# Graph attention on eight cores: all heads' denominators in one PSUM bank, and the last stage in another order

## The chip, the cores and the metric

The kernel runs on the 8 cores of one Trainium2 chip. Each core works on its own 512 of the 4096 nodes, gets all of its inputs, and exchanges nothing with the others. The metric is the device time of the slowest core in microseconds. The engines are named as in the profile: PE is TensorE, DVE is VectorE, ACT is ScalarE, POOL is GpSimd, SP is the engine that issues the DMAs. PEld is the loading of a matmul's stationary operand, which overlaps PE.

## The reference

Two graph attention layers follow each other, both with a layer norm and a ReLU in front and the input added behind. Layer 0 has one head. Layer 1 is the one that the change touches. Cut to what matters:

```python
e = S1[rows[:, None], kidx] + S2[rows[None, :], kidx]      # one score per pair of nodes and head, 8 heads
e = jnp.where(valid, jax.nn.leaky_relu(e, negative_slope=NEG_SLOPE), 0.0)
attn = jax.nn.softmax(e, axis=1)                           # over the neighbours j
out = jnp.einsum('ijh,jhd->ihd', attn, Vh).reshape(n, h * d)
return out @ Pw + Pb
```

The softmax is computed as two sums over j for each head: the weighted values (the numerator, 64 features) and the weights alone (the denominator, one number per node i). They are divided at the end. `adj` holds only 0 and 1 here, so that two classes of edges (`kidx` 0 and 1) occur.

## The kernel before

The neighbours j are cut into 32 tiles of 128. For each class of edges, tile and head, DVE makes T, a 128x512 block of factors (line 1010, one instruction per head). ACT makes Ws, the tile's features scaled per head (line 632), and M, the mask of the class (lines 617 and 622). PE then multiplies both ways: `values` (line 1545) has the stationary operand Ws of 64 columns, so that two heads run side by side, and `weights` (line 1552) has a stationary operand of 32 equal columns `dd`, at column position 32 times the head's number in its group of four, so that four heads run side by side. Every fp32 matmul stands in the profile as two. `Q` is 0 for heads 0 to 3 and 1 for heads 4 to 7; each quad has three PSUM banks, two for the values and one for its denominators.

The work is in three segments: class 0 tiles 0 to 15, class 0 tiles 16 to 31, class 1 tiles 0 to 31 (64 tiles of work in all). They run from 230 us to the end. The order on PE is written out by hand: from the second segment on, `products_of_two` takes two tiles at a time, values first in one pair and weights first in the next, so that equal shapes follow each other over two pairs. T has four places, so DVE can be up to some tiles ahead of PE.

When a segment ends, ACT copies its PSUM banks to accS (line 646, `evacuate`, six banks). During the next segment PE takes them one at a time at the tiles of FIRST_TURNS or LATER_TURNS: the value banks are multiplied with the projection Wb (`projected`, line 1599, four matmuls of two halves), the two denominator banks are transposed (line 1612, four 128x128 transposes each). ACT and DVE merge the result into O (per node, head and feature) and den.

The last segment has its own end. The products of its last three tiles are cut into Q 0 and Q 1, so that quad 0's banks are complete earlier. Then, for each quad: ACT evacuates the denominators (line 646), PE transposes them (`last_dens`, line 1635), DVE runs thirteen small operations (lines 1173 to 1188) with an Exp on ACT in between (line 687) that give the factors fab, PE projects the values (line 1599), DVE multiplies them with fab out of PSUM (line 1192) and adds them over heads (lines 1197 to 1200). The old sums O are scaled on POOL (line 362, heads 0 to 3, then 4 and 5) and ACT (line 760, heads 6 and 7) and added over heads on PE by matmuls with the identity (`total`, line 1648). Line 1202 adds that to the result, and SP stores it.

Of the kernel before, what the change touches and what calls it, by code (L numbers as in the profile page):

```python
# [7 lines left out]
def graph_attention_share(nc, x, adj, W0, a0, QKV, a1, Pw, Pb, out):  # L8
# [25 lines left out]
    IB = CH // P  # L34
# [36 lines left out]
    OLD_P = (4, 6)  # L71
# [6 lines left out]
    with ctx:  # L78
# [3 lines left out]
        def sb(scope, name, shape, dt):  # L82
# [51 lines left out]
        sT = sb(ctx, "sT", [KH, CH], f32)  # L134
# [17 lines left out]
                    + (2 + US) * CH * 2 + 14 * IB * H * 4 + IB * F * 4)  # L152
# [3 lines left out]
        qkv = A0s[0:F + 1, :, 0:HD]  # L156
        spare = bt[:, :, :].rearrange("p t c -> p (t c)")
# [31 lines left out]
        accS = sb(l1, "accS", [P, 6, CH], f32)  # L189
# [10 lines left out]
        res = sb(l1, "res", [P, IB, F], f32)  # L200
        l1.close()
# [37 lines left out]
        fab_made, old_p, old_s = sem("fab_made"), sem("old_p"), sem("old_s")  # L239
        scaled, new_s, total_ps = sem("scaled"), sem("new_s"), sem("total_ps")  # L240
        den_done, den_tr, den_got, proj_ps = sem("den_done"), sem("den_tr"), sem("den_got"), sem("proj_ps")
# [27 lines left out]

        def turn(n, num, Q):  # L270

            first = n * NT - US
            return num * NQ + Q + 1 if num < first else first * NQ + Q * US + num - first + 1

# [28 lines left out]
        def _(sp):  # L303
# [22 lines left out]
            sp.dma_start(s_dram, sT[:, :]).then_inc(s_st, 16)  # L326
# [23 lines left out]
        @block.gpsimd  # L350
        def _(pool):
            nc.gpsimd.memset(identF[:, :], 0.0).then_inc(pool_id, 1)
            pool.wait_ge(pool_id, 1)
            nc.gpsimd.affine_select(out=identF[:, :], in_=identF[:, :], compare_op=ALU.not_equal, fill=1.0, base=0,
                                    pattern=[[-1, P]], channel_multiplier=1).then_inc(ident, 1)

            def program(kvals):
                segs = segments(kvals)
                pool.wait_ge(merged, 4 * (len(segs) - 2))
                for Q, (h0, h1) in enumerate(((0, OLD_P[0]), OLD_P)):  # L360
                    pool.wait_ge(fab_made, Q + 1)
                    nc.gpsimd.tensor_tensor(
                        O[:, :, h0:h1, :], O[:, :, h0:h1, :],
                        fab[:, 0, :].rearrange("p (b h) -> p b h", h=H)[:, :, h0:h1].unsqueeze(3)
                        .to_broadcast([P, IB, h1 - h0, F]), ALU.mult).then_inc(old_p, 1)
            both_paths(pool, program)
# [4 lines left out]
        def _(act):  # L371
# [165 lines left out]
            def own_out():  # L537
                act.wait_ge(own_ps, 1)
                nc.scalar.activation(sT[:, :], ps[0:KH, 6, :], ACT.Copy).then_inc(own_sb, 1)
# [50 lines left out]
            def program(kvals):  # L590
# [34 lines left out]
                def stage(S, jt, heads=range(H)):  # L625
# [3 lines left out]
                    for h in heads:  # L629
                        if h % 4 == 0 and num >= WS:  # L630
                            act.wait_ge(pe_quad, (num - WS) * NQ + h // 4 + 1)
# [5 lines left out]
                def evacuate(g, b):  # L637
                    if g == last_seg and b % 3 == 2:
                        act.wait_ge(den_done, b // 3 + 1)
                    elif g == last_seg:  # L640
                        act.wait_ge(pe_quad, (n * NT - US) * NQ + b // 3 + 1)
                    else:
                        act.wait_ge(pe_quad, (segs[g][0] * NT + segs[g][2] - 1) * NQ + b // 3 + 1)
                    if g > 0:
                        act.wait_ge(acc_tr, g * 6)
                    nc.scalar.activation(accS[:, b, :], ps[:, b, :], ACT.Copy).then_inc(acc_ev, 1)  # L646

                def transposed(g, b, turn):

                    act.wait_ge(acc_tr, g * 6 + turn + 1)  # L650
                    tr = ps[:, 6 + turn % 2, :].rearrange("p (b c) -> p b c", b=IB)
                    Q = b // 3
                    if b % 3 == 2:
                        if g >= 2:
                            act.wait_ge(scaled, g)
                        nc.scalar.activation(
                            (den if g == 0 else denT)[:, :].rearrange("p (b h) -> p b h", h=H)[:, :, 4 * Q:4 * Q + 4],
                            tr.rearrange("p b (h r) -> p b h r", r=32)[:, :, :, 0], ACT.Copy).then_inc(accT_done, 1)
                        return
                    h = 4 * Q + 2 * (b % 3)  # L660
# [12 lines left out]
                def old_sums(g, h):  # L673

                    act.wait_ge(ab_done, g)
                    act.wait_ge(accT_done, 6)
# [6 lines left out]
                def factors(g, *halves):  # L683
                    act.wait_ge(ab_arg, g)
                    heads = slice(4 * halves[0], 4 * halves[0] + 4) if halves else slice(0, H)
                    dst, src = (a[:, :, :].rearrange("p m (b h) -> p m b h", h=H)[:, :, :, heads] for a in (ab, abarg))
                    nc.scalar.activation(dst, src, ACT.Exp).then_inc(ab_done, 1)
# [28 lines left out]
                for g, (S, j0, j1) in enumerate(segs):  # L716
# [3 lines left out]
                    for jt in range(j0, j1):  # L720
                        at = jt - j0
                        if S > 0 or jt > 0:
                            if g < last_seg or jt < NT - US:
                                stage(S, jt)
                            elif jt == NT - US:
                                stage(S, jt, range(4))
# [6 lines left out]
                        if g > 0 and at == 0:  # L733
                            for b in range(6):
# [12 lines left out]
                for Q in range(NQ):  # L747
                    for jt in range(NT - US, NT):
                        if Q > 0 or jt > NT - US:
                            stage(n - 1, jt, range(4 * Q, 4 * Q + 4))  # L750
                for Q in range(NQ):
                    for b in (2, 0, 1):
                        evacuate(last_seg, 3 * Q + b)
# [965 lines left out]
```

## Time and profile before

| | |
|---|---|
| median of 3 runs | 612.73 us (611.65 to 612.75) |
| profiled execution, span of its slowest core | 611.7 us |
| spans of the 8 cores | 608.1 to 611.7 us |
| busy PE, DVE, ACT, POOL | 583.2, 569.0, 430.6, 3.6 us |
| granted TensorE clock, mean of the core | 0.989 |
| DVE line 1010, three groups (512 instructions) | 347.5 us busy; one takes 0.744 to 0.745 us, the next starts before it ends |
| PE lines 1545 and 1552 | 233.5 and 123.5 us |

The span goes from the first to the last instruction of one execution on the slowest core. Busy shares are averages over stages: layer 0 up to 230 us waits in part for DMA, layer 1 has two engines, PE and DVE, that are both near 100%. Durations of matmuls are modelled, and matmuls that run side by side are each counted, so PE's pace is read from the starts of successive groups and from the chain.

### The profile page before, as it was taken

To read this page: it belongs to the slowest core of one execution; us is meant where nothing else is said; L and a number is where in the kernel's file an instruction comes from. 1 tells how busy PE (TensorE), PEld (TensorE's weight loads), DVE (VectorE), ACT (ScalarE), POOL (GpSimd) and SP (SyncE) were. 2 spreads that over 40 slices of the span, in tenths; PEclk is the share of its full clock that TensorE was granted. 3 is DMA by queue.
4 is the path that set the end of the run, shared out by engine and by line. 5 is a ranking of instruction groups with operands and counts; after the bars stand their busy time and mean duration, and the time that the engine had idled before them with its cause. 6 is when DMAs were issued, how large, how long until landed. Compare 5 with 4: busy or idle time off the path is not lost.

```text
span 611.7 us, 9583 instructions; the slowest of 8 cores (608.1 to 611.7 us)
## 1 busy us (share of the span) xinstructions
PE 583.2 (95%) x3533; PEld 199.2 (33%) x3533; DVE 569.0 (93%) x883; ACT 430.6 (70%) x944; POOL 3.6 (1%) x8
## 2 busy tenths in 40 slices
PE   4599999999999989988999899999999999999997
PEld 4334423223323223222333233333333333333325
DVE  6799888999998899999999999998999999999945
ACT  3879979979866759554768765955966769595512
POOL 0000000000000000000000000000000000000001
PEclk9799999999999999999999899999999999999999
DMA  8999999999999833000003000000000000000000
GB/s 245 299 339 338 334 334 343 344 341 344 341 314 325 293 138 138 1 2 1 1 1 139 1 0 2 1 2 1 1 1 1 1 1 2 1 1 1 2 1 12
DMA packets 11285, 76.25 MB, mean 125 GB/s; under 512 B 2073, under 2 KB 2073, under 8 KB 2658
## 3 DMA queue, kind: packets, MB, share of 16 engines
q1 hardware_dynamic: 11234, 75.59, 36.7%
q8 instruction: 30, 0.49, 0.3%
q14 instruction: 21, 0.17, 0.1%
HBM read 75.31 MB, written 0.28 MB: 124 GB/s over the span
## 4 chain that ended last, share of the span: by engine, by line
PE 69%; DVE 21%; issue 4%; DMA 4%; ACT 2%; POOL 0%; DVEq 0%; POOLq 0%; ACTq 0%
PE ps L1545 27%; PE ps L1345 15%; PE ps L1552 13%; DVE T L1010 9%; PE ps L1354 8%; DVE T0s L1010 4%; DMA raw<-in_adj 3%; DVE T L877 3%; DVE x_h L1010 2%; PE ps L1599 1%; PE ps L1375 1%; DMA x_h<-in_x 1%; PE ps L1215 1%; PE ps L1265 1%; ACT pos L382 1%
## 5 line engine op out<-in xcount | busy, mean ns | idle before, releaser
L1010 DVE SCALAR_TENSOR_TENSOR T<-R,th,M 128x512 f32<-128x512 f32 x272 | 183.4, 744 | 0.0
L877 DVE SCALAR_TENSOR_TENSOR T<-r,th,pos 128x1024 f32<-128x1024 f32 x128 | 158.2, 1278 | 13.3 <-PE ps L1354 7.0
L382 ACT ACTIVATE pos<-raw 128x2048 bf16<-128x2048 int32 x64 | 120.8, 1906 | 25.7 <-DMA raw<-in_adj 25.5
L632 ACT ACTIVATE Ws<-h,bt 128x64 f32<-128x64 f32 x512 | 128.9, 337 | 12.3 <-PE ps L1552 8.0
L1345 PE MATMUL ps<-T,wh 128*64 128x512 f32 x512 | 121.0, 608 | 5.7 <-DVE T L877 5.7
L1545 PE MATMUL ps<-T,Ws 128*64 128x512 f32 x544 | 124.2, 599 | 0.0
L1010 DVE SCALAR_TENSOR_TENSOR T0s<-R,th,M 128x512 f32<-128x512 f32 x136 | 93.9, 744 | 0.4 <-PE ps L1552 0.3
L622 ACT ACTIVATE M<-Mt,onesF 128x512 bf16<-128x512 bf16 x64 | 46.2, 722 | 46.7 <-DVE T L1010 24.2
L1010 DVE SCALAR_TENSOR_TENSOR x_h<-R,th,M 128x512 f32<-128x512 f32 x104 | 70.2, 745 | 3.0 <-ACT M L622 3.0
L1552 PE MATMUL ps<-T,bt 128*32 128x512 f32 x544 | 64.4, 595 | 3.7 <-DVE T L1010 3.7
L1354 PE MATMUL ps<-T,d0e 128*32 128x512 f32 x512 | 64.4, 606 | 1.0 <-DVE T L877 1.0
L1545 PEld LDWEIGHTS ps<-T,Ws 128*64 128x64 f32 x544 | 37.7, 137 | 81.7 <-issue 80.8
L1545 PE MATMUL ps<-T0s,Ws 128*64 128x512 f32 x272 | 62.1, 597 | 0.7 <-issue 0.6
L1345 PEld LDWEIGHTS ps<-T,wh 128*64 128x64 f32 x512 | 33.6, 137 | 77.5 <-issue 70.0
L1545 PE MATMUL ps<-x_h,Ws 128*64 128x512 f32 x208 | 47.2, 594 | 0.0
L617 ACT ACTIVATE Mt<-code,classneg 128x512 bf16<-128x512 int8 x64 | 45.4, 710 | 0.2 <-issue 0.2
L1552 PE MATMUL ps<-T0s,bt 128*32 128x512 f32 x272 | 33.1, 598 | 1.0 <-DVE T0s L1010 1.0
L1545 PEld LDWEIGHTS ps<-T0s,Ws 128*64 128x64 f32 x272 | 18.7, 136 | 37.1 <-issue 36.2
L1552 PEld LDWEIGHTS ps<-T,bt 128*32 128x32 f32 x544 | 16.1, 109 | 43.8 <-issue 42.5
L1552 PE MATMUL ps<-x_h,bt 128*32 128x512 f32 x208 | 26.0, 611 | 2.2 <-DVE x_h L1010 2.2
L646 ACT ACTIVATE accS<-ps 128x512 f32<-128x512 f32 x18 | 9.7, 598 | 22.8 <-PE ps L1552 13.4
L1545 PEld LDWEIGHTS ps<-x_h,Ws 128*64 128x64 f32 x208 | 14.6, 137 | 30.5 <-issue 30.5
(221 smaller groups left out, 336.0 us busy)
## 6 DMA issues: line engine op xcount, KB each, us to landing
raw<-in_adj SPq DMA_DIRECT2D x64, 1024.0 KB, 18.8
R<-row_scores SPq DMA_DIRECT2D x3, 2048.0 KB, 7.9
x_h<-in_x SPq DMA_DIRECT2D x2, 512.0 KB, 5.3
A0s<-in_qkv SPq DMA_DIRECT2D x1, 390.0 KB
bt<-in_a SPq DMA_DIRECT2D x1, 256.0 KB
row_scores<-sT SPq DMA_DIRECT2D x1, 144.0 KB
bt<-in_Pw SPq DMA_DIRECT2D x1, 128.0 KB
out<-res SPq DMA_DIRECT2D x1, 128.0 KB, 2.1
```

Source lines behind the costliest of these rows:

```text
L382: nc.scalar.activation(pos[:, u // 2 % PN, :, u % 2 * CH:(u % 2 + 1) * CH], raw[:, u % RS, :, :], ACT.Relu)\
L617: nc.scalar.activation(Mt[:, u, :], code[:, jt, :], ACT.Abs, bias=classneg[:, S:S + 1])\
L622: nc.scalar.activation(M[:, m, :], Mt[:, u, :], ACT.Relu, bias=onesF[:, 0:1], scale=-1.0)\
L632: w = nc.scalar.activation(Ws[:, u, h, :], h0[:, jt, :], ACT.Copy, scale=dd[:, jt, S * H + h:S * H + h + 1])
L646: nc.scalar.activation(accS[:, b, :], ps[:, b, :], ACT.Copy).then_inc(acc_ev, 1)
L877: nc.vector.scalar_tensor_tensor(out=T0[:, num % TS, :], in0=r0[:, p % 2, :], scalar=th0[:, jt:jt + 1], in1=pos[:, (p * NG1 + jt // UJ) % ...
L1010: p = nc.vector.scalar_tensor_tensor(out=T[u][:, h, :], in0=R[g % 2][:, h, :], scalar=th[:, jt, S * H + h:S * H + h + 1], in1=M[:, num % U ...
L1215: last = nc.tensor.transpose(ps[:, g, q * P:(q + 1) * P], h0[:, 8 * g + 2 * q:8 * g + 2 * q + 2, :].rearrange("p t f -> p (t f)"), identF[ ...
L1345: last = nc.tensor.matmul(ps[F * half:F * half + F, bank, :], W0e[:, jq * TG + e, :], moving(e, half), start=first and e == 0, stop=last_j ...
L1354: last = nc.tensor.matmul(ps[r:r + 32, bank + 1, :], d0e[:, jt:jt + 1].to_broadcast([P, 32]), moving(e, half), start=first, stop=last_jq, ...
L1545: last = nc.tensor.matmul(ps[p0:p0 + F, 3 * Q + hh // 2, :], Ws[:, w, h, :], T[u][:, h, :], start=(jt == j0), stop=(jt == j1 - 1))
L1552: last = nc.tensor.matmul(ps[32 * hh:32 * hh + 32, 3 * Q + 2, :], dd[:, jt, S * H + h:S * H + h + 1].to_broadcast([P, 32]), T[u][:, h, :], ...
```

## The change

Denominators: a zero-interleaved copy dz of the weights dd is made on POOL (one copy in each of two parts for class 0, one for class 1, after one memset). The stationary operand of `weights` is then a pair of adjacent columns of dz: (dd, 0) for heads 0 to 3, (0, dd) for heads 4 to 7. Head h and head h+4 thereby accumulate in rows 0 and 1 of the same 32 partitions of one bank. Five banks are evacuated per segment and four transposes are made instead of eight. The small buffer sT is moved onto A0s.

Last tiles: up to the third-last tile all go in pairs. Of the last two, all weights come first, then the values of quad 0, the transposes, and the rest of the values with the projections between.

End: one set of small operations for all eight heads; POOL scales heads 0 to 3 of O and adds them over heads in two more instructions; DVE scales heads 4 to 7, adds them, and takes the projections one after the other.

In the diff, the lines with `evacuate` are ACT's last ones, and those from `dve.wait_ge(accT_done` on stand behind DVE's small operations.

```diff
+    VALUE_BANK, DEN_BANK = (0, 1, 3, 4), 2
+    NB = 5
-    TURNS = (2, 5, 0, 1, 3, 4)
-    FIRST_TURNS, LATER_TURNS = (2, 3, 6, 8, 10, 12), (2, 3, 12, 15, 18, 21)
+    TURNS = (4, 0, 1, 2, 3)
+    FIRST_TURNS, LATER_TURNS = (2, 6, 8, 10, 12), (2, 12, 15, 18, 21)
...
+                def dz_copy(S, t0, t1):
+
+                    nc.gpsimd.tensor_copy(dz[:, S % 2, t0:t1, 1:HZ:2], dd[:, t0:t1, S * H:(S + 1) * H]).then_inc(dz_made, 1)
...
+                half = O[:, :, 0:4, :]
+                nc.gpsimd.tensor_tensor(half, half, by_head(fab[:, 0, :])[:, :, 0:4].unsqueeze(3)
+                                        .to_broadcast([P, IB, 4, F]), ALU.mult).then_inc(old_p, 1)
+                pool.wait_ge(old_p, 1)
+                nc.gpsimd.tensor_tensor(O[:, :, 0:2, :], O[:, :, 0:2, :], O[:, :, 2:4, :], ALU.add).then_inc(old_p, 1)
+                pool.wait_ge(old_p, 2)
+                nc.gpsimd.tensor_tensor(O[:, :, 0, :], O[:, :, 0, :], O[:, :, 1, :], ALU.add).then_inc(sum_p, 1)
...
+                evacuate(last_seg, NB - 1)
+                evacuate(last_seg, 0)
+                evacuate(last_seg, 1)
+                factors(last_seg)
+                evacuate(last_seg, 2)
+                evacuate(last_seg, 3)
...
+                dve.wait_ge(accT_done, last_seg * NB)
+                link(nc.vector.tensor_tensor(O[:, :, 4:8, :], O[:, :, 4:8, :],
+                                             fab0[:, :, 4:8].unsqueeze(3).to_broadcast([P, IB, 4, F]), ALU.mult))
+                added(4, 2)
+                added(4, 1)
+                projected(0)
+                projected(1)
+                link(nc.vector.tensor_tensor(res[:, :, :], O[:, :, 4, :], x1[:, :, :], ALU.add))
+                dve.wait_ge(sum_p, 1)
+                link(nc.vector.tensor_tensor(res[:, :, :], O[:, :, 0, :], res[:, :, :], ALU.add))
+                projected(2)
+                link(nc.vector.tensor_tensor(accT[:, :, 0, :], accT[:, :, 0, :], accT[:, :, 1, :], ALU.add))
+                link(nc.vector.tensor_tensor(res[:, :, :], accT[:, :, 0, :], res[:, :, :], ALU.add))
+                projected(3)
+                nc.vector.tensor_tensor(res[:, :, :], accT[:, :, 6, :], res[:, :, :], ALU.add).then_inc(fstep, 1)
...
                     def weights(Q):
+                        if jt == j0 and g > 0:
+                            pe.wait_ge(acc_ev, g * NB)
+                        pe.wait_ge(dz_made, 1 if g == 0 else S + 2)
                         for hh in range(4):
                             h = 4 * Q + hh
-                            last = nc.tensor.matmul(ps[32 * hh:32 * hh + 32, 3 * Q + 2, :],
-                                                    dd[:, jt, S * H + h:S * H + h + 1].to_broadcast([P, 32]),
-                                                    T[u][:, h, :], start=(jt == j0), stop=(jt == j1 - 1),
-                                                    tile_position=(0, 32 * hh))
+                            pair = dz[:, S % 2, jt, 2 * h + 1 - Q:2 * h + 3 - Q]
+                            last = nc.tensor.matmul(ps[32 * hh:32 * hh + 2, DEN_BANK, :], pair,
+                                                    T[u][:, h, :], start=(jt == j0 and Q == 0),
+                                                    stop=(jt == j1 - 1 and Q == 1), tile_position=(0, 32 * hh))
...
+                (ready0, values0, weights0), (ready1, values1, weights1) = tile(last_seg, NT - 2), tile(last_seg, NT - 1)
+                for ready, weights in ((ready0, weights0), (ready1, weights1)):
+                    for Q in range(NQ):
+                        ready(Q)
+                        weights(Q)
+                values0(0).then_inc(pe_quad, 1)
+                pe.wait_ge(acc_ev, last_seg * NB + 1)
+                pe.wait_ge(accT_done, last_seg * NB)
+                for i in range(IB):
+                    last = nc.tensor.transpose(ps[:, 6, i * P:(i + 1) * P], accS[:, NB - 1, i * P:(i + 1) * P], identF[:, :])
+                last.then_inc(den_tr, 1)
+                values1(0).then_inc(pe_quad, 1)
+                values0(1).then_inc(pe_quad, 1)
                 last_values(0)
                 last_values(1)
-                products(last_seg, NT - US + 2, 1)
...
+                values1(1).then_inc(pe_quad, 1)
                 last_values(2)
                 last_values(3)
...
```

`projected(v)` on DVE is one multiplication of 128x512 out of PSUM, and for v = 1 and 2 one addition of 128x512, for v = 3 one of 128x256. `added(h, parts)` adds heads h+parts and on to heads h and on: 128x512 for parts 2, 128x256 for parts 1. `link` makes the next instruction wait until this one is done.

## Rows read from the trace of the kernel before

**Rows 1.** Busy time in one stretch; columns are us, then PE, PEld, DVE, ACT, POOL.

```profile
346.00:591.00 245.00, 244.59 (x1484) 80.10 (x1488) 237.69 (x372) 164.79 (x516) 0.00 (x0) 0.99 0.00 1
```

**Rows 2.** The chain of waits from 346 us on: start us, us, what.

```profile
346.36 1.93 PE ps L1552 x8
...
355.96 1.02 PE ps L1612 x8
...
445.89 1.02 PE ps L1612 x8
...
460.93 13.88 PE ps L1545 x64
...
474.82 7.00 PE ps L1552 x64
...
570.30 10.45 PE ps L1545 x48
...
591.76 1.87 PE ps L1545 x8
```

**Rows 3.** Timeline of DVE: start us, us, engine, line, instruction.

```profile
362.05 5.37 DVE L1010 SCALAR_TENSOR_TENSOR x_h<-R,th,M 128x512 f32<-128x512 f32 x8
...
584.33 2.74 DVE L1010 SCALAR_TENSOR_TENSOR x_h<-R,th,M 128x512 f32<-128x512 f32 x4
```

**Rows 4.** Timeline of PE, one weights group in the middle.

```profile
369.11 1.90 PE L1552 MATMUL ps<-x_h,bt 128*32 128x512 f32 x16
```

**Rows 5.** Timeline of PE at the end.

```profile
593.56 0.66 PE L1635 MATMUL ps<-identF,accS 128*128 128x128 f32 x4
...
594.15 1.94 PE L1545 MATMUL ps<-T,Ws 128*64 128x512 f32 x8
...
597.01 2.05 PE L1599 MATMUL ps<-Wb,accS 128*128 128x128 f32 x16
...
601.85 0.66 PE L1635 MATMUL ps<-identF,accS 128*128 128x128 f32 x4
```

**Rows 6.** Timeline of DVE at the end.

```profile
594.32 0.17 DVE L1173 COPY denT<-ps 128x16 f32<-128x16 f32 x1 [7.25 <-PE ps L1635]
...
595.66 0.17 DVE L1181 TENSOR_TENSOR abarg<-tiny 128x16 f32<-128x16 f32 x1
...
596.13 0.18 DVE L1183 TENSOR_TENSOR den<-den,ab 128x16 f32<-128x16 f32 x1 [0.30 <-ACT ab L687]
...
596.92 0.17 DVE L1187 TENSOR_TENSOR fab<-ab,rden 128x16 f32<-128x16 f32 x1
...
597.01 0.17 DVE L1188 TENSOR_TENSOR fab<-ab,rden 128x16 f32<-128x16 f32 x1
...
605.51 1.29 DVE L1192 TENSOR_TENSOR accT<-ps,fab 128x512 f32<-128x512 f32 x2
...
606.83 0.69 DVE L1197 TENSOR_TENSOR accT<-accT 128x512 f32<-128x512 f32 x1
...
607.56 0.42 DVE L1199 TENSOR_TENSOR accT<-accT 128x256 f32<-128x256 f32 x1
...
608.67 0.42 DVE L1202 TENSOR_TENSOR res<-ps,res 128x256 f32<-128x256 f32 x1 [0.22 <-PE ps L1648]
```

**Rows 7.** Timeline of ACT at the end.

```profile
590.81 1.09 ACT L646 ACTIVATE accS<-ps 128x512 f32<-128x512 f32 x2 [1.25 <-PE ps L1545]
...
595.87 0.23 ACT L687 ACTIVATE ab<-abarg 128x32 f32<-128x32 f32 x1 [3.97 <-DVE abarg L1181]
```

**Rows 8.** Timeline of POOL at the end.

```profile
597.25 1.90 POOL L362 TENSOR_TENSOR O<-O,fab 128x1024 f32<-128x1024 f32 x1 [595.78 <-DVE fab L1187]
...
605.47 1.05 POOL L362 TENSOR_TENSOR O<-O,fab 128x512 f32<-128x512 f32 x1 [6.31 <-DVE fab L1187]
```

**Rows 9.** Weight loads by shape; busy us, mean ns.

```profile
L1552 PEld LDWEIGHTS ps<-T,bt 128*32 128x32 f32 x544 | 16.1, 109 | 43.8 <-issue 42.5 <-ACT Ws L632 0.6
...
L1298 PEld LDWEIGHTS ps<-bt 128*1 128x1 f32 x16 | 0.9, 83 | 0.8 <-issue 0.8
```

More of the change, by code:

```diff
@@ L156, in graph_attention_share @@
         qkv = A0s[0:F + 1, :, 0:HD]
+        sT = A0s[0:KH, 2, :]
         spare = bt[:, :, :].rearrange("p t c -> p (t c)")
@@ L681, in old_sums, with factors @@
                     w.then_inc(old_scaled, 1)
-                def factors(g, *halves):
+                def factors(g):
                     act.wait_ge(ab_arg, g)
-                    heads = slice(4 * halves[0], 4 * halves[0] + 4) if halves else slice(0, H)
-                    dst, src = (a[:, :, :].rearrange("p m (b h) -> p m b h", h=H)[:, :, :, heads] for a in (ab, abarg))
-                    nc.scalar.activation(dst, src, ACT.Exp).then_inc(ab_done, 1)
+                    nc.scalar.activation(ab[:, :, :], abarg[:, :, :], ACT.Exp).then_inc(ab_done, 1)
                 def wrap_up(jt):
@@ L733, in program @@
                         if g > 0 and at == 0:
-                            for b in range(6):
+                            for b in range(NB):
                                 evacuate(g - 1, b)
@@ L1148, in program @@
                         dve.wait_ge(tab_exp, 4)
-                    for jt in range(j0, j1 if g < last_seg else j1 - US):
+                    for jt in range(j0, j1):
                         if g == 0 and jt == 1:
@@ L1201, in program @@
-                dve.wait_ge(total_ps, 1)
-                nc.vector.tensor_tensor(res[:, :, :], ps[:, 0, 0:IB * F].rearrange("p (b f) -> p b f", f=F), res[:, :, :],
-                                        ALU.add).then_inc(fstep, 1)
+                pres, t1, t2, Lp = (by_head(tiny[:, m, :]) for m in range(4))
+                arg0, arg1 = (by_head(abarg[:, m, :]) for m in range(2))
+                ab0, ab1 = (by_head(ab[:, m, :]) for m in range(2))
+                fab0, fab1 = (by_head(fab[:, m, :]) for m in range(2))
@@ new lines, in program, with added @@
+                link(nc.vector.tensor_tensor(t2, denTA, ab1, ALU.mult))
+                link(nc.vector.tensor_tensor(denA, denA, t2, ALU.add))
+                link(nc.vector.reciprocal(rdenA, denA))
+                nc.vector.tensor_tensor(fab0, ab0, rdenA, ALU.mult).then_inc(fab_made, 1)
+                link(nc.vector.tensor_tensor(fab1, ab1, rdenA, ALU.mult))
+                def added(h, parts):
+                    link(nc.vector.tensor_tensor(O[:, :, h:h + parts, :], O[:, :, h:h + parts, :],
+                                                 O[:, :, h + parts:h + 2 * parts, :], ALU.add))
@@ L1639, in last_values @@
-                def last_values(m):
-                    pe.wait_ge(acc_ev, last_seg * 6 + (2, 3, 5, 6)[m])
-                    if m == 3:
-                        pe.wait_ge(den_got, 1)
-                    projected((2, 7, 5, 6)[m], (0, 1, 3, 4)[m]).then_inc(proj_ps, 1)
-                def total(h):
-                    return nc.tensor.matmul(ps[:, 0, 0:IB * F], identF[:, :], O[:, :, h, :], start=(h == 0), stop=(h == H - 1))
-                for jt in range(NT - US, NT):
-                    products(last_seg, jt, 0)
@@ L1665, in program @@
-                for h in range(*OLD_P):
-                    total(h)
-                for h in range(OLD_P[1], H):
-                    pe.wait_ge(old_s, (h - OLD_P[1] + 1) * IB)
-                    last = total(h)
-                last.then_inc(total_ps, 1)
             both_paths(pe, program)
```

231 lines of the change are left out of this document (93 added, 138 removed).

## The prediction

> **What bounds the kernel now.** I read the busy times by stretch first, then the chain of waits, then the timelines of single engines. From 346 to 591 us PE is busy 244.6 of 245 us and DVE 237.7 [rows 1]. Both look full, so the chain has to decide. Its last wait of PE on DVE in layer 1 is the one before the group at 346.36; from there every piece up to 594 us is PE's, without a gap [rows 2]. So a microsecond taken off PE after 346 us comes off the end, as long as DVE stays ahead; one taken off DVE or ACT there does not.
>
> How far ahead is DVE? The tile x_h that DVE finishes at 362.05 + 5.37 = 367.42 is used by the weights group that starts at 369.11 [rows 3, 4]. Its first half is DVE's 2.65 us earlier and is used at once; the second half, 8 instructions later (0.87 us), at 369.98, so the slack is some 2.5 us. Later PE falls behind by the projections. DVE's last tile is done at 587.07 [rows 3].
>
> Behind 591 us the views to read are the timelines of the end. What ends there is a path through two rounds: denominators of quad 0, then those of quad 1. The second round's transposes start at 601.85 [rows 5], and DVE's last addition ends at 608.67 + 0.42 = 609.09 [rows 6]. The store and its landing stand behind it, unchanged by the edit.
>
> **The pace of PE.** 64 values instructions take 13.88 us and 64 weights instructions 7.00 [rows 2]. That is 0.217 and 0.109 us each, with some 0.14 us for each change of shape inside (8 values alone take 1.87, of which 8 x 0.217 = 1.73 are pace, rows 2). The denominators' operand shrinks from 32 columns to 2, but it is T of 512 columns that streams, so I take the weights at the same pace.
>
> **Part 1, the middle.** Two groups of eight transposes stand in the chain, 1.02 us each, at 355.96 and 445.89 [rows 2]. Four remain. The same four between values cost 594.15 - 593.56 = 0.59 us [rows 5]. Saved: 2 x (1.02 - 0.59) = 0.86 us, both behind 346 us. The 2.5 us of slack above covers 0.43 at the first place; by the second place PE is further behind. I count all 0.86; the bounds are 0 (if DVE is late after all) and 0.86.
>
> Loading a weight of one column takes 83 ns where 32 columns take 109 [rows 9]. In steady flow the load is hidden. Only behind a change of shape can it stand on the path, at most 15 times behind 346 us by the layout of pairs, so the bounds are 0 and 15 x 0.026 = 0.4 us. I take 0, since the chain shows no loads.
>
> The added waits on dz_made are met long before, and the 7.00 us group of 64 weights consists of 32 with waits in front of each quad and 32 without, at one pace; cost 0. At a segment's start values wait for two or four banks instead of three or six, and the weights for all five, four values groups later; cost 0. ACT evacuates one bank less, which is off the path. The memset of dz is done while the first loads run. The three copies on POOL deliver to PE well before it needs them. What they might do to DVE is under the rivals. sT on A0s moves no instruction.
>
> **Part 2, the last tiles.** I run the new order from 570.30, where before 48 values stood [rows 2]. With the pair 28, 29 now complete there are 64 values: 570.30 + 13.88 = 584.18. Then the weights of tiles 28 to 31, 64 instructions: 591.18. Tile 31 is needed from 589.4 on and DVE is done at 587.07 [rows 3]. Values of quad 0, tile 30: + 1.87 = 593.05. ACT has the denominators copied by 591.9. Transposes: 593.64. DVE's copy of them started 0.76 us behind their start [rows 5, 6], so now at 593.81. The small operations up to abarg took 594.32 to 595.83 [rows 6]; 32 columns for 16 add about 0.1 us, so abarg is there at 595.42.
>
> Here the order on ACT matters. ACT copies banks 0 and 1 in front of the Exp. They wait for the values of quad 0, tile 31: 593.64 + 1.87 = 595.51. The copies take 1.09 us [rows 7]: 596.65. So Exp starts at 596.68, not 595.45, and costs 1.2 us by that. DVE resumed 0.26 us behind the start of Exp [rows 6, 7]: 596.94. From there to the end of fab0 it was 597.09 - 596.13 = 0.96 [rows 6], + 0.08 for the width: 597.98, and fab1 ends at 598.07.
>
> PE meanwhile: values of quad 0 (tile 31) and quad 1 (tile 30), 3.6 us, to 597.24; two projections, 2.05 [rows 5], to 599.3; values to 601.2; ACT copies bank 3 by 601.8; the third projection is there at about 602.9.
>
> **Part 3, DVE's last run.** Durations: 128x512 out of PSUM 1.29 / 2 = 0.65; 128x512 in SBUF 0.69; 128x256 0.42 [rows 6]. With 0.04 between linked operations (607.52 to 607.56, rows 6): 0.69, 0.73, 0.47. For 128x1024 the step from 256 to 512 columns (0.27) is taken twice more: 1.22 + 0.04 = 1.26. The list: scale O 1.26, two additions 0.73 + 0.47 = 2.46. Projection 0: 0.69 = 3.15. Projection 1: 0.69 + 0.73 = 4.57. Two additions to res: 0.94 = 5.51. Projection 2: 0.69 + 0.73, then 0.47 + 0.47 = 7.87. Projection 3: 0.69 + 0.47 + 0.43 = 9.46.
>
> So DVE ends at 598.07 + 9.46 = 607.53, against 609.09: 1.56 us earlier. It is DVE alone that bounds this run: the third projection is wanted at 598.07 + 5.51 = 603.58 and is there 0.7 us before. POOL scales 1024 columns in 1.90 and 512 in 1.05 [rows 8]; a start 0.16 us behind fab0, + 1.90, + 1.05 for the addition of 512, + 0.63 for that of 256 by the same slope, and 0.1 between, give sum_p at 601.9. It is wanted at 598.07 + 5.04 = 603.1. What left the path is the second round: its transposes, 13 small operations and Exp, and the matmuls of `total`.
>
> **Sum.** 0.86 + 1.56 = 2.42 us. The sum is made in one execution with a span of 611.7 us; the median of the runs is 612.73, 1.0 more, and I take the difference off the median: 610.3 us.
>
> **Rivals.**
>
> A. *POOL and DVE get in each other's way.* New is that POOL reads two tensors of SBUF while DVE does the same. Before, they ran together only at 605.47, and DVE's operand was in PSUM: 0.65 us each, undisturbed [rows 6, 8]. At 597.25 POOL ran while DVE was mostly idle. So no row shows the case. If the two take turns by whole instructions, DVE's scaling (1.26), POOL's (1.90), DVE's addition (0.73), POOL's (1.05), DVE's, and POOL's last against a PSUM operation, DVE loses 1.90 + 1.05 = 2.95 us, or 3.58 if POOL comes first. That decides: above 2.4 us the whole gain is gone. The three copies on POOL meet DVE's line 1010 or 877, which read two SBUF tensors as well, in front of 346 us, where DVE is the bound. By POOL's slope their 128, 128 and 256 columns are 0.4, 0.4 and 0.6 us at most. The time is 610.3 + 3.3 = 613.6, up to 615.3 with the copies. For it: both instructions are ready within 0.1 us of each other at fab0, so they will meet. Against it: nothing in the trace; POOL's 1.90 us for 1024 columns leaves room on any shared path.
> A page of the Trainium skill, "SBUF — State Buffer", section "Who interferes with whom", states this rule: a DVE instruction with two SBUF inputs contends with a GpSimd instruction that reads SBUF, and whoever issues first holds the port for the whole instruction. No row here shows it or speaks against it.
>
> B. *The same in part:* DVE loses about half, 1.5 us, because some of POOL's work falls beside PSUM operations or the sharing is finer. 611.8 us.
>
> C. *The 0.86 us of the middle is lost* to DVE, since DVE's tile of 8 instructions takes 5.37 us [rows 3] and PE's (13.88 + 7.00) / 4 = 5.22 [rows 2]. Then only the end counts: 611.2 us. Against it: 2.5 us of slack.
>
> D. *The two-column operands don't run side by side.* If four heads ran in sequence, weights would cost 7.0 us more per four tiles' 7.00 three times over, 5.25 us a tile, over 300 us in all. No row shows two columns in four positions; for it to pack speaks that the position is given as before.
>
> **How the numbers follow.** Forecast 0.42, own range 609.4 to 611.3 (0.4 us of weight loads on one side; small operations or a late third projection on the other). A 0.30, B 0.17, C 0.08, D 0.03. What a measurement can tell from no change is 0.2%, 1.2 us: faster is below 611.5, slower above 613.95. Forecast and C give 0.48 faster, B 0.06, together 0.54 or so. Slower is D and four tenths of A: 0.15. The rest, 0.31, is the same. The range goes from 609.3 to 614.0: it leaves out the top of A, D, and a little below.
>
> **What would show it.** Two groups of four transposes of about 0.6 us for eight of 1.02. Weights at 7.00 per 64. No gap of PE from about 346 on. Exp behind the copies of banks 0 and 1. DVE's run behind fab1 at 9.5 us: if the additions of 128x512 show more than 0.69 us, or gaps stand in front of them while POOL is busy, it is A or B. Line 1010 above 0.745 us at the three copies is A's other half. If the third projection is what DVE waits for, part 2 is wrong.

## The result, and the profile after

The changed kernel takes 622.9 us (median of 4 runs, 622.56 to 624.07), the kernel before 612.67 on the same chip: a ratio of 1.0173, 95% interval 1.0159 to 1.0187. It is 10.2 us slower where 2.4 us faster was forecast, and outside the range.

The page of the changed kernel, its line of busy times and two of its groups (columns as in the table of before: busy and mean ns, then the idle time in front and its releaser):

```profile
span 619.2 us, 9505 instructions; the slowest of 8 cores (616.6 to 619.2 us)
...
PE 576.9 (93%) x3505; PEld 189.0 (31%) x3505; DVE 573.2 (93%) x873; ACT 425.9 (69%) x930; POOL 38.1 (6%) x13
...
L374 POOL COPY dz<-bt 128x128 f32<-128x128 f32 (+1 forms) x3 | 31.4, 10487 | 313.0 <-ACT bt L629 313.0
...
L1578 PE MATMUL ps<-T0s,dz 128*2 128x512 f32 x272 | 34.3, 619 | 9.9 <-POOL dz L374 8.8
```

POOL is busy 38.1 us where it was 3.6, and 31.4 of these are three copies of 128x128 and 128x256 numbers. A weights group of PE waited 8.8 us for POOL. PE itself does less work than before (576.9 us against 583.2, with a part of it at half clock, below). The timeline of POOL (start us, us, engine, line, instruction):

```profile
226.78 0.68 POOL L374 COPY dz<-bt 128x128 f32<-128x128 f32 x1 [224.36 <-ACT bt L629]
316.13 30.73 POOL L374 COPY dz<-bt 128x128 f32<-128x128 f32 x2 [88.68 <-ACT bt L629]
603.69 1.90 POOL L390 TENSOR_TENSOR O<-O,fab 128x1024 f32<-128x1024 f32 x1 [256.83 <-DVE fab L1189]
605.67 2.12 POOL L393 TENSOR_TENSOR O<-O 128x512 f32<-128x512 f32 x1
607.87 1.05 POOL L395 TENSOR_TENSOR O<-O 128x256 f32<-128x256 f32 x1
```

The first copy takes 0.68 us. The second has the same shape and takes 30.35 of the 30.73 us of its line; the third, of 256 columns, takes 0.44. This is line 374 by its shortest, median and longest instruction (ns):

```profile
L374 POOL COPY dz<-bt x3: 437/675/30350, 226.8 to 346.4; 128x128 f32<-128x128 f32 x2, 128x256 f32<-128x256 f32 x1
```

So the 30.35 us cannot be the copy's own work. What happened around 346 us stands in the timelines of DVE and PE:

```profile
330.34 10.67 DVE L1025 SCALAR_TENSOR_TENSOR T<-R,th,M 128x512 f32<-128x512 f32 x16
340.94 5.37 DVE L1025 SCALAR_TENSOR_TENSOR x_h<-R,th,M 128x512 f32<-128x512 f32 x8
348.65 5.39 DVE L1025 SCALAR_TENSOR_TENSOR T0s<-R,th,M 128x512 f32<-128x512 f32 x8 [2.34 <-PE ps L1578]
```

```profile
333.84 3.95 PE L1567 MATMUL ps<-T,Ws 128*64 128x512 f32 x16
346.62 3.59 PE L1578 MATMUL ps<-T0s,dz 128*2 128x512 f32 x16 [8.83 <-POOL dz L374]
```

DVE runs line 1025 (line 1010 of before) without a pause from 315 to 346.3, then stops: all four places of T are full, and PE hasn't freed one. PE has stood still since 337.8, waiting for POOL's copy. And POOL's copy ends at 346.48, 0.17 us after DVE stopped. The three waits form a ring that only DVE's full buffers broke. The chain of waits shows what it cost (start us, us, what):

```profile
316.13 30.36 POOL dz L374
346.62 9.48 PE ps L1578 x64
...
363.71 7.02 PE ps L1567 x32
370.73 6.98 PE ps L1578 x64
```

The 64 weights instructions behind the gap take 9.48 us against 6.98 in the next such group, because the granted clock of TensorE was 0.50 of full speed at 346 to 347 us, the lower of its two levels, behind 8.8 us of idleness (columns as in [rows 1]; the clock is the third number from the end):

```profile
346.60:346.80 0.20, 0.17 (x4) 0.13 (x8) 0.00 (x0) 0.00 (x0) 0.20 (x1) 0.50 0.00 0
```

The values group behind the transposes starts at 363.71; the same group started at 356.99 before, the end of the 1.02 us of transposes that start at 355.96 [rows 2].

At the end, DVE's run behind the factors:

```profile
599.40 0.21 DVE L1175 COPY denT<-ps 128x32 f32<-128x32 f32 x1 [5.75 <-PE ps L1664]
...
603.52 0.18 DVE L1190 TENSOR_TENSOR fab<-ab,rden 128x32 f32<-128x32 f32 x1
603.74 2.93 DVE L1212 TENSOR_TENSOR O<-O,fab 128x1024 f32<-128x1024 f32 x1
606.71 2.50 DVE L1194 TENSOR_TENSOR O<-O 128x512 f32<-128x512 f32 x2
...
616.00 0.42 DVE L1225 TENSOR_TENSOR res<-accT,res 128x256 f32<-128x256 f32 x1
```

Its scaling of 128x1024 takes 2.93 us, and its two additions 2.50 instead of the 1.15 that two such additions took before [rows 6]. POOL's scaling above starts 0.05 us ahead of DVE's. Before, DVE's last addition started at 608.67 [rows 6].

### The profile page after: what moved, and what is told of

Same layout as the page of the kernel before. It is cut to its first block, busy times and chain, and to the rows that moved or that the text cites. A ratio compares the mean times of both kernels' runs of the same rounds, so it can differ in the third digit from the quotient of the medians.

```text
span 619.2 us, 9505 instructions; the slowest of 8 cores (616.6 to 619.2 us)
## 1 busy us (share of the span) xinstructions
PE 576.9 (93%) x3505; PEld 189.0 (31%) x3505; DVE 573.2 (93%) x873; ACT 425.9 (69%) x930; POOL 38.1 (6%) x13
## 4 chain that ended last, share of the span: by engine, by line
PE 70%; DVE 19%; POOL 5%; issue 3%; ACT 1%; DMA 1%; DVEq 0%; ACTq 0%
PE ps L1567 25%; PE ps L1367 16%; PE ps L1578 14%; PE ps L1376 8%; DVE T L1025 7%; POOL dz L374 5%; DVE T0s L1025 4%; DVE T L892 3%; PE ps L1616 1%; DMA x_h<-in_x 1%; PE ps L1247 1%; PE ps L1397 1%; PE ps L1237 1%; PE ps L1287 1%; PE ps L1428 0%
## 5 line engine op out<-in xcount | busy, mean ns | idle before, releaser
L1578 PE MATMUL ps<-T,dz 128*2 128x512 f32 x544 | 64.3, 598 | 3.8 <-issue 3.8
L374 POOL COPY dz<-bt 128x128 f32<-128x128 f32 (+1 forms) x3 | 31.4, 10487 | 313.0 <-ACT bt L629 313.0
L1578 PE MATMUL ps<-T0s,dz 128*2 128x512 f32 x272 | 34.3, 619 | 9.9 <-POOL dz L374 8.8
L675 ACT ACTIVATE accS<-ps 128x512 f32<-128x512 f32 x15 | 8.1, 596 | 28.5 <-PE ps L1567 15.7
L1578 PEld LDWEIGHTS ps<-T,dz 128*2 128x2 f32 x544 | 13.1, 85 | 47.6 <-issue 46.5
L1578 PE MATMUL ps<-x_h,dz 128*2 128x512 f32 x208 | 24.7, 592 | 0.0
```

The lines of the kernel that those rows point to most:

```text
L374: nc.gpsimd.tensor_copy(dz[:, S % 2, t0:t1, 1:HZ:2], dd[:, t0:t1, S * H:(S + 1) * H]).then_inc(dz_made, 1)
L675: nc.scalar.activation(accS[:, b, :], ps[:, (*VALUE_BANK, DEN_BANK)[b], :], ACT.Copy).then_inc(acc_ev, 1)
L1578: last = nc.tensor.matmul(ps[32 * hh:32 * hh + 2, DEN_BANK, :], pair, T[u][:, h, :], start=(jt == j0 and Q == 0), stop=(jt == j1 - 1 and Q ...
```

## The experiments

All times are medians. On the chips of the experiments the kernel before took 613.4, 613.9, 614.1 and 616.3 us, so the ratios are what to compare. Four steps of the argument are tried: the copies, the end, what a pause of DVE does, and 1.8 us that no timeline shows.

**The copies on ScalarE.**

```diff
-                pool.wait_ge(tab_exp, 6)
-                dz_copy(0, JE, NT)
...
+                        act.wait_ge(tab_exp, 6)
+                        dz_copy(0, JE, NT)
+                        dz_copy(1, 0, NT)
```

The copy in it is now an activation with the function Copy.

> The changed kernel with the three copies of the denominators' weights made on ScalarE instead of GpSimd; nothing else. Theory S (GpSimd's second copy, 30.4 us long in the changed kernel against 0.68 us for the same shape earlier, is starved by VectorE's back-to-back two-input instructions and holds up TensorE): TensorE's 8.8 us gap at 338 to 346.6 and the 9.48 us for the next 64 weights instructions (6.98 elsewhere) go; the first values group behind the transposes starts at about 356.5 instead of 363.7, and the time falls by some 7.2 us to 615.7. Rival P (the two-column operands or the shared bank slow TensorE, the copy is only late with it): the time stays at 622 to 623 and a gap of TensorE stays.

Measured: 615.03 us, ratio 1.0025 (1.0013 to 1.0036). Its chain:

```profile
356.50 7.02 PE ps L1564 x32
363.51 6.98 PE ps L1575 x64
```

The gap and the half clock are gone, and the group of 363.71 starts at 356.50. PE still waits 0.71 and 1.61 us in front of two weights groups before 349, about as in the kernel before (0.59 and 1.59). So the copies on POOL made the gap, and rival P falls: the two-column operands cost PE nothing (6.98 us per 64, against 7.00 before, rows 2). What held the copy is the question of the third and fourth experiments.

Against the changed kernel it is 0.0148 of the time, 9 us, but only 7.2 us between the spans of the two profiled cores. The profiled core of this run is a late one: it is 2.8 us behind the median of its die (612.0 against 609.2), and its 16 instructions of line 1025 that started at 330.34 in the changed kernel start 1.4 us later:

```profile
331.77 10.67 DVE L1022 SCALAR_TENSOR_TENSOR T<-R,th,M 128x512 f32<-128x512 f32 x16
```

The medians of the two dies differ by 9.0 and 9.4 us between the two profiles (618.2 and 618.8 against 609.2 and 609.4), which agrees with the ratio.

**GpSimd's work at the end taken away.**

```diff
-                half = O[:, :, 0:4, :]
+                half = O[:, :, 0:4, 0:1]
```

and the same in the two additions. This kernel has ScalarE's copies too, and it leaves out most of the old sums of heads 0 to 3.

> As the kernel with the copies on ScalarE, but GpSimd's three instructions of the end work on one feature of 64 only (the scaling and adding of most of the old sums of heads 0 to 3 is left out). Theory A (in the end GpSimd's reads of SBUF hold up VectorE): VectorE's scaling of 1024 columns takes 1.22 us instead of 2.93, its additions 0.69 and 0.42 instead of 1.65 and 0.84; 3.1 us less than the kernel with the copies on ScalarE, 612.6 if that is at 615.7. Rival T (the end is bound by TensorE's projections): at most 1 us less, and VectorE waits for a projection instead.

Measured: 611.86 us, ratio 0.9975 (0.9963 to 0.9987): 3.2 us less than the one before it. DVE and POOL in its timeline:

```profile
595.65 1.26 DVE L1208 TENSOR_TENSOR O<-O,fab 128x1024 f32<-128x1024 f32 x1
596.94 1.15 DVE L1190 TENSOR_TENSOR O<-O 128x512 f32<-128x512 f32 x2
...
604.88 0.42 DVE L1221 TENSOR_TENSOR res<-accT,res 128x256 f32<-128x256 f32 x1
```

```profile
595.60 0.23 POOL L377 TENSOR_TENSOR O<-O,fab 128x16 f32<-128x16 f32 x1 [593.19 <-DVE fab L1185]
595.91 1.07 POOL L379 TENSOR_TENSOR O<-O 128x8 f32<-128x8 f32 x1
```

DVE's operations have their undisturbed lengths again. POOL's addition of 8 numbers per partition takes 1.07 us here: it waits in its turn until DVE's scaling ends at 596.91. So theory A holds in both directions, in whole instructions.

**The copies added to the kernel before, with nobody waiting for them.**

```diff
+            nc.gpsimd.memset(dz[:, :, :, :], 0.0).then_inc(dz_zero, 1)
+                pool.wait_ge(tab_exp, 2)
+                dz_copy(0, 0, JE)
+                pool.wait_ge(tab_exp, 6)
+                dz_copy(0, JE, NT)
+                dz_copy(1, 0, NT)
```

The small buffer sT is moved onto A0s here as well.

> The kernel before, with only the memset and the three copies on GpSimd added; nobody waits for them. Theory S: the copy issued at 316 us does not end within microseconds but lasts until VectorE pauses. In the kernel before VectorE has no wait between 316 us and 410 us, only small linked operations at 367 to 370, so the copy ends at about 368 or at 410, not at 346; VectorE keeps 0.744 us per instruction and the time is that of the kernel before within 0.5 us, plus whatever the copies add outside the span. Rival D (a copy of this form against VectorE simply runs at a slow fixed rate): it takes 30 us again and ends at 346. Rival V (VectorE loses too): line 1010 gets longer and the time rises by 1 us or more. Device time less span of the slowest core was about 1.0 us for the kernel before and 3.5 us for the changed one: if the memset or the copies cause that, this kernel has 3.5 as well.

Measured: 613.68 us, ratio 1.0007 (0.9997 to 1.0017). POOL's second copy, and DVE where it ends:

```profile
315.53 54.51 POOL L367 COPY dz<-bt 128x128 f32<-128x128 f32 x1 [88.69 <-ACT bt L614]
```

```profile
368.26 0.17 DVE L1065 TENSOR_TENSOR tiny<-LE,tiny 128x32 f32<-128x32 f32 x1
...
369.77 0.29 DVE L1069 TENSOR_TENSOR cst<-tiny 128x32 f32<-128x32 f32 x1
370.10 2.82 DVE L1025 SCALAR_TENSOR_TENSOR T0s<-R,th,M 128x512 f32<-128x512 f32 x4
```

The same operation on cst in the kernel before:

```profile
370.28 0.17 DVE L1054 TENSOR_TENSOR cst<-tiny 128x32 f32<-128x32 f32 x1
```

Now that nobody waits for it the copy lasts 54.51 us and ends at 370.04. Rival D (a slow fixed rate) would have had it end at 346. At 370.04 DVE is at the end of cst (line 1069), which takes 0.29 us there and 0.17 in the kernel before. The instruction behind cst waits for its result, so DVE stands from 370.06 to 370.10. This stop did not let the copy in: on all eight cores the copy was over some 0.02 us before it. The instruction in front of cst ended at 369.85, and the copy ended 0.20 us behind that; in the changed kernel it ended 0.17 us behind DVE's last instruction. So it got in between that instruction and the end of cst. A like operation at 368.26 let nothing in. What differs at cst is that the instruction behind it waits for it; whether that is the reason isn't shown.

DVE loses next to nothing. Its line 1025 has medians of 743 to 745 ns; cst is 0.11 us longer, and the slowest instruction of line 1025, the one beside the third copy, takes 0.83 us (min, median and max ns):

```profile
L1025 DVE SCALAR_TENSOR_TENSOR T0s<-R,th,M x136: 703/744/830, 229.6 to 569.3; 128x512 f32<-128x512 f32 x136
```

Rival V, which wanted 1 us or more, falls.

**A pause in the changed kernel.** Behind tiles 16, 17 and 18 (the first three of the second segment), DVE waits for its own result:

```diff
                         probs(g, jt)
+                        if g == 1 and jt < j0 + 3:
+                            dve.wait_ge(t_made, (S * NT + jt + 1) * NQ)
```

> The changed kernel with its copies on GpSimd as they are, and VectorE waits for its own last instruction behind each of tiles 15 to 18 of class 0 (three waits, some 0.1 us each). Theory S (GpSimd's read gets in only where VectorE stands still, and a stop of 0.1 us is enough): the second copy ends at the first of these waits, near 330 us at the latest, not at 346; the third at the next one; TensorE's gap at 338 to 346.6 goes and the time is that of the kernel with the copies on ScalarE, within 0.7 us: about 7.3 us under the changed kernel, 1.0025 times the kernel before. Rival W (VectorE must stand for as long as the copy lasts, 0.4 us, or must wait for another engine): the copy still ends near 346 and the time stays near 1.017 times the kernel before.

Measured: 616.05 us, ratio 1.0045 (1.0029 to 1.0061). The copies (min, median and max ns) and DVE:

```profile
L374 POOL COPY dz<-bt x3: 702/974/14463, 227.4 to 331.2; 128x128 f32<-128x128 f32 x2, 128x256 f32<-128x256 f32 x1
```

```profile
328.32 2.72 DVE L1025 SCALAR_TENSOR_TENSOR T0s<-R,th,M 128x512 f32<-128x512 f32 x4
331.08 3.55 DVE L1025 SCALAR_TENSOR_TENSOR T<-R,th,M 128x512 f32<-128x512 f32 x5
```

The second copy now lasts 14.46 us, from 316.76 to 331.22, where DVE stood from 331.04 to 331.08. The wait that I had placed behind tile 15 in the expectation stands behind tile 16, so it came at 331. It was early enough: the 8.8 us gap is gone. Waits of 0.04 us give back about 8 of the 10 us. Rival W falls, and with the first experiment this shows the cause of the gap: the copy on POOL, held off by DVE's instructions. The rest over the first experiment, 0.002 of the time, lies at the edge of what the intervals tell apart.

The third copy tells something else. POOL starts it while DVE works again:

```profile
331.16 0.97 POOL L374 COPY dz<-bt 128x256 f32<-128x256 f32 x1
```

```profile
331.75 0.90 DVE L1025 SCALAR_TENSOR_TENSOR T<-R,th,M 128x512 f32<-128x512 f32 x1
```

It takes 0.97 us where it took 0.44 with DVE idle, and DVE's second instruction behind the pause takes 0.90 us where its neighbours take 0.73 to 0.75. That instruction starts at 331.75, before the one in front of it ends at 331.83, so DVE did not stop there. So this copy got in between two two-input instructions that follow each other, and cost DVE 0.17 us. It is so on all eight cores (0.97 to 1.00 us, and 0.90).

**The end reordered, in three steps,** all with ScalarE's copies. First, DVE takes the two ready projections out of PSUM before it scales heads 4 to 7:

```diff
+                projected(0)
+                projected(1, False)
                 dve.wait_ge(accT_done, last_seg * NB)
...
                 added(4, 1)
-                projected(0)
-                projected(1)
+                link(nc.vector.tensor_tensor(accT[:, :, 0:2, :], accT[:, :, 0:2, :], accT[:, :, 2:4, :], ALU.add))
```

> The kernel with the copies on ScalarE, and at the end VectorE takes the two projections out of PSUM before it scales heads 4 to 7, so that GpSimd's 1.90 us scaling stands beside operations with one SBUF operand. Theory A: the two projections take 0.65 us each and are not held up, the scaling takes 1.2 to 1.7 us, and the time is 1 to 1.7 us below the kernel with the copies on ScalarE. Rival T: no difference.

Measured: 613.27 us, ratio 1.0001 (0.9987 to 1.0016), 1.5 us less in the ratio than the first experiment. 

```profile
596.10 1.53 DVE L1198 TENSOR_TENSOR accT<-ps,fab 128x512 f32<-128x512 f32 x2 [0.37 <-PE ps L1614]
597.66 1.22 DVE L1211 TENSOR_TENSOR O<-O,fab 128x1024 f32<-128x1024 f32 x1
598.92 2.51 DVE L1191 TENSOR_TENSOR O<-O 128x512 f32<-128x512 f32 x2
```

```profile
595.71 1.90 POOL L377 TENSOR_TENSOR O<-O,fab 128x1024 f32<-128x1024 f32 x1 [593.30 <-DVE fab L1186]
597.69 2.32 POOL L380 TENSOR_TENSOR O<-O 128x512 f32<-128x512 f32 x1
```

The projections run beside POOL's scaling at full speed; they differ from the scaling and the additions in that one of their operands is in PSUM. Then the meeting comes one step later: DVE's additions take 2.51 us and POOL's 2.32.

Second, Exp ahead of the evacuation of banks 0 and 1:

```diff
+                factors(last_seg)
                 evacuate(last_seg, 0)
                 evacuate(last_seg, 1)
-                factors(last_seg)
```

> The kernel with ScalarE's copies and the projections first at the end, and on ScalarE the Exp now stands ahead of the evacuation of banks 0 and 1. Theory: VectorE's 1.5 us wait for Exp goes (Exp at 593.8 instead of 594.97 in the profile of the copies on ScalarE), fab is there 1.2 us earlier; but the first projection is ready only at the old time, so VectorE then waits up to 1.2 us there: between 0 and 0.6 us gained, 1.000 to 0.999 of the kernel before. Rival: VectorE's own length of work behind fab1 bounds the end, then the whole 1.2 us is gained: 0.998.

Measured: 612.84 us, ratio 0.9986 (0.9972 to 1.0): 0.9 us in the ratio, of which the intervals leave anything from none to twice that open. Exp starts as soon as abarg is ready (ACT's 3.46 us of idle time in front of it are ended by DVE), and DVE waits for the projection instead:

```profile
595.26 0.18 DVE L1187 TENSOR_TENSOR fab<-ab,rden 128x32 f32<-128x32 f32 x1
597.02 1.53 DVE L1198 TENSOR_TENSOR accT<-ps,fab 128x512 f32<-128x512 f32 x2 [1.58 <-PE ps L1614]
```

Third, POOL starts only behind DVE's scaling, which stands in front of the projections again, and POOL's additions are made on PE:

```diff
-                pool.wait_ge(fab_made, 1)
+                pool.wait_ge(o_scaled, 1)
...
+                pe.wait_ge(old_p, 1)
+                for h in range(4):
+                    last = nc.tensor.matmul(ps[:, 0, 0:IB * F], identF[:, :], O[:, :, h, :], start=(h == 0), stop=(h == 3))
```

> As the last one, and GpSimd starts to scale heads 0 to 3 only when VectorE has scaled heads 4 to 7; GpSimd's two additions are made on TensorE as sums in PSUM, as in the kernel before. Theory A: VectorE's scaling takes 1.22 us, GpSimd's 1.90 stands beside the two projections out of PSUM and holds up at most one addition by half a microsecond, the additions take 0.69 and 0.42; the end comes 1.4 to 2.2 us before that of the kernel with the projections first: 0.9965 to 0.998 of the kernel before. Rival T (the wait for the last projections bounds it): 0.9995 or more, VectorE idle before the third projection.

Measured: 611.37 us, ratio 0.9963 (0.995 to 0.9975).

```profile
594.22 1.23 DVE L1205 TENSOR_TENSOR O<-O,fab 128x1024 f32<-128x1024 f32 x1
595.70 0.69 DVE L1194 TENSOR_TENSOR accT<-ps,fab 128x512 f32<-128x512 f32 x1 [0.26 <-PE ps L1612]
...
597.32 1.18 DVE L1187 TENSOR_TENSOR O<-O 128x512 f32<-128x512 f32 x2
...
600.39 0.69 DVE L1194 TENSOR_TENSOR accT<-ps,fab 128x512 f32<-128x512 f32 x1 [0.71 <-PE ps L1612]
...
604.41 0.43 DVE L1220 TENSOR_TENSOR res<-ps,res 128x256 f32<-128x256 f32 x1
```

```profile
595.59 1.90 POOL L377 TENSOR_TENSOR O<-O,fab 128x1024 f32<-128x1024 f32 x1 [593.17 <-DVEq L1207]
```

DVE's scaling takes 1.23 us and its additions 1.18, POOL's scaling fits beside the projections. DVE now waits 0.71 us for the third projection. This is 0.4% faster than the kernel before, with the interval below 1, and a little more than expected.

**What the span doesn't show.** In every run I took the device time less the span of the slowest core. The kernel before has 1.84 us (1.75 to 1.92 in 30 runs), the lone copies 1.84, but the changed kernel 3.5 and its relatives 3.6 (3.42 to 3.88). With ScalarE's copies the slowest core's span has a median of 611.4 us, 0.15 under that of the kernel before, and yet the kernel is slower. The spans hold the instructions; the programs differ in length too. Both branches of the program, the one for this input and the one for up to nine classes, lie in each engine's program, and the untaken one is jumped over at the end. I lengthened the untaken branch of the gated kernel:

```diff
             with eng.Else():
                 program(list(range(KC)) + [-1])
+                for _ in range(pad):
+                    eng.sem_inc(pad_sem, 1)
```

> The gated kernel with 125, 49 and 26 semaphore increments more in the branch of the program that is not taken here (for adjacencies with more classes), on TensorE, ScalarE and VectorE, so that each engine's program is as long as in the kernel before. The executed instructions are the same. Theory L (the 1.8 us that the changed kernel and its relatives spend outside the profiled span, 3.6 against 1.84, come from where the jump over that branch lands in an engine's program): device time less span falls to about 1.85 us and the time by 1.8. Rival N (it has to do with what is executed): it stays at 3.6.

> The gated kernel with 26 semaphore increments in the branch not taken, on VectorE alone. Theory L with VectorE, which works to the end, as the engine: device time less span 1.85 us. Else 3.6.

> The gated kernel with 125 semaphore increments in the branch not taken, on TensorE alone, whose program is the longest. Theory L with TensorE as the engine: device time less span 1.85 us. Else 3.6.

The padded kernels ran on another chip than the first one of this table, so the difference is the column to compare.

| kernel | device time | median span | difference | ratio |
|---|---|---|---|---|
| gated, not padded | 611.37 us | 607.7 | 3.67 | 0.9963 |
| all three padded | 609.19 us (2 runs) | 607.3 | 1.89 | 0.9921 (0.9892 to 0.995) |
| VectorE alone, 26 | 609.53 us (3 runs) | 607.6 | 1.82 | 0.9935 (0.9906 to 0.9964) |
| TensorE alone, 125 | 611.3 us (4 runs) | 607.65 | 3.6 | 0.9951 (0.9928 to 0.9973) |

It is VectorE's program: 26 instructions that are never executed take 1.8 us away. The two padded kernels beat the kernel before and the changed one; each ratio rests on few runs, but the intervals stay below 1. Then the same on the changed kernel, and the opposite on the kernel before:

> The changed kernel as it is, with 26 semaphore increments more on VectorE in the branch that is not taken. Theory L: device time less span falls from 3.5 to 1.85 us, the span stays at 619 to 620; 621.2 on the chip on which the changed kernel had 622.9, 1.0145 times the kernel before instead of 1.0173. Rival (the padding only helps the gated kernel): 1.0173.

> The kernel before with 230 semaphore increments on VectorE in the branch not taken: its program then is 267072 bytes, 16384 more than the changed kernel's 250688. Theory L with a repeat every 16384 bytes (256 instructions) or a part of it: device time less span rises from 1.84 to 3.6 us and the time by 1.8. If it stays at 1.84, the changed kernel's extra time depends on something else of its position, which stays open.

Measured: the changed kernel, padded, 624.38 us against 616.33 for the kernel before on that chip, ratio 1.0126 (1.0105 to 1.0146), difference 1.79 us; the kernel before, shifted by 230 instructions, 617.63 us, ratio 1.0024 (1.0009 to 1.0038), difference 3.63 us. So the kernel before can be given the 1.8 us too, without a change in what it executes.

## Why the prediction was wrong, point by point

**Part 1, the transposes: right, and some 0.6 us more.** Four transposes stand where eight did, 0.58 us from 363.13 to 363.71. PE's way from the first values group of tiles 18 and 19 to the values of tiles 26 and 27 of class 1 was 348.30 to 570.30 before; with ScalarE's copies it is 348.89 to 568.76, 2.1 us less. 0.86 of these are the transposes, some 0.3 the segment boundary (two values groups in 13.88 us instead of 14.16), which I had put at 0, and about 0.3 the weights (6.98 for 7.00, 3.54 for 3.57 in each stretch). The last 0.65 is half clock in the first group before (7.67 us there, 7.02 later), and it is no gain of the change: from 346 to 350 us the profiled core of the kernel before had a granted clock of 0.54 to 0.60, its other seven cores 1.00.

**Part 1, "the three copies on POOL deliver to PE well before it needs them": this step failed.** It had no row under it. The second copy is issued at 316.1 and needed at 337.8, and I took 0.4 us by POOL's slope. It took 30.35 us. PE stood for 8.83 us, and its next 64 instructions took 2.5 us more at half clock; 2.3 us of waiting that the kernel with ScalarE's copies has there fell away. The sign of the whole result is decided here, with some 9 us. I had looked for what POOL does to DVE, and not for what DVE does to POOL. The chain could have raised the question: in front of 346 us DVE is the bound, so it doesn't pause, and what DVE holds off is held off for long. The rows to look at were DVE's own, 24 instructions of line 1010 and more in sequence, every one with two operands in SBUF.

**Parts 2 and 3, the end: right as a count of DVE's work. The term that failed is POOL's cost to DVE, put at nothing in the sum; it was 3.0 us.** From the end of the last weights to the end of fab1 I had 591.18 to 598.07, 6.89 us; measured 596.84 to 603.70, 6.86. The run of DVE behind it I put at 9.46 us; with POOL's work taken away it is 9.65 (595.65 to 605.30). With POOL's work it is 12.68 (603.74 to 616.42). The additional 3.0 us are rival A, near its lower bound (2.95 to 3.58). POOL's last addition took 1.05 us where I had put 0.63, but nobody waited for it. The rule that stands beside rival A, of the Trainium skill, "SBUF — State Buffer", section "Who interferes with whom", says that a two-input DVE instruction and a GpSimd instruction that reads SBUF contend and that the first to issue keeps the port for its whole instruction. The turns at the end agree with it (POOL 603.69 to 605.59, DVE's scaling until 606.67). In the middle I read the rule as letting POOL in after at most one DVE instruction. The third copy of the pause experiment did just that, but the second copy did not: DVE's instructions kept it out for 14, 30 and 54 us. The measurement decides.

**"The difference off the median": this failed by 1.7 us.** I took the time outside the span as fixed. It rose from 1.84 to 3.5 us with VectorE's program. The 1.0 us of the prediction compares the span of one execution with the median of others; within one execution it is 1.84 on the chips of the experiments.

**The rivals.** A was the nearest, and had the two engines and the operands right; it had the wrong loser in the middle. For the three copies it allowed 1.4 us lost by DVE and gave 615.3 us as its top; DVE lost next to nothing by them, and PE lost the time. B, C and D did not occur. The range ended at 614.0 because A's top was cut off and no case had POOL as the late one.

The account in the medians of the slowest core's span: the change without POOL's work -3.5 us (608.05 against 611.55), POOL's work at the end +3.35 (611.4), and outside the span +1.7. The copies on POOL are what is left, +8.7, so that the four make the 10.2 us measured; the 9 us of the first experiment are the check on that term. Of the 3.5 us, 2.4 were forecast and some 0.6 are in part 1; the last half a microsecond is not explained.

## What to carry to other kernels

Before work is given to an engine that shares a path with the bound engine, ask which of the two gets in first, and when the busy one pauses: here a run of instructions without a wait kept a short copy out for 30 and 54 us. If the copy must stay there, one wait of the busy engine on its own result at the place where the copy is due was enough here; moving the copy to ScalarE was as good or a little better. And compare device time less span between two kernels before explaining a difference of a few microseconds by the timeline.

## What was not expected of the hardware

- A copy of 128x128 numbers from SBUF by POOL took 0.68 us, 14.5, 30.4 and 54.5 us, with DVE's two-input instructions at 0.744 us meanwhile. Twice it ended 0.17 to 0.18 us behind the place where DVE stopped, once for 0.04 us and once for 2.3; once it ended beside a small operation of DVE, before such a stop. A copy that came right behind the pause got in between two instructions of DVE and cost it 0.17 us. Why these two places between instructions let a copy in, and some eighty in front of the first of them did not, the runs don't say.
- 26 never executed instructions in VectorE's program removed 1.8 us of device time outside the span, and 230 added as much in another kernel. Those 230 make its program 16384 bytes (256 instructions) longer than the changed kernel's, which agrees with a dependence on the position modulo 256 instructions or a part of that. Whether the time goes at the jump or elsewhere, and where the good positions end, stays open. 125 on TensorE changed nothing.
- Behind 8.8 us without work TensorE's granted clock was 0.50; the next 64 instructions took 9.48 us for 6.98.
